# A two-layer transformer with routed mixtures on one core: each mixture's tokens routed sequence by sequence into fixed regions, and the second attention's output projection moved into that stage

## The diff under test

`project_out1`, `norm_and_gate`, `route`, `scatter_rows` and `shared_expert` become one block, `dispatch` (its shared-expert pieces in a class `Shared`), used for both mixtures.

- Each expert has a fixed region of 33 tiles in `x_rows`, so a token's row depends only on earlier tokens. A sequence's rows are known as soon as that sequence is ranked, and are scattered then. A running `base` for each expert carries over to the next sequence (`put`).
- Ranks and counts of a sequence come from one group of products with bfloat16 ones and zeros that accumulate in one bank (`rank`): 9 products for mixture 0, 17 for mixture 1.
- Instead of the whole of `x_rows`, one blank tile behind each expert's last row is written, at an address read from `tails`, and 7 spare tiles.
- The tiles of an expert are no longer consecutive in HBM, so SP reads the number of each tile from a table (`value_load` of `tile_source`) before its load. The number of expert tiles stays 39 and 71.
- The output projection of attention1 is done sequence by sequence inside the block, straight from `heads`, through one bank of PSUM for the turned halves and one for the products. The latter is the shared expert's.
- `xn` has two buffers for each choice, by sequence, where `xn_all` held all four.

The new order on PE, ACT, DVE, POOL and SP, cut to its core (`statistics`, `choose`, `put` and `tile_table` are the vector work of before on one sequence at a time):

```diff
+def dispatch(nc, kit, sem, tag, x, ident, eps, gate_dram, bias_dram, starts_dram, numbers_dram, choices, x_rows, w_loads,
+             weights, tile_expert, tile_source, xt_all, shared, heads, wo_dram):
...
+            @block.sync
+            def _(sp):
+                if heads is not None:
+                    sp.dma_start(wo[:], wo_dram).then_inc(wo_loaded, 16)
...
+                    sp.dma_start(to[:], frm).then_inc(w_loaded, 16)
+                sp.wait_ge(blank_made, 2)
+                sp.dma_start(x_rows[E * REGION:E * REGION + SPARE].rearrange("n p d -> p n d"), blank[:, E:, :])\
+                    .then_inc(cleared, 16)
+                sp.wait_ge(tails_done, 1)
+                for e in range(E):
+                    tail = sp.value_load(tails[0:1, e:e + 1], min_val=0, max_val=E * REGION * P - P)
+                    sp.dma_start(x_flat[bass.ds(tail, P), :], blank[:, e, :]).then_inc(cleared, 16)
...
+                for b in range(BATCH):
+                    pool.wait_ge(xn_done, (b + 1) * TILES)
+                    pool.wait_ge(numbered, (b + 1) * choices)
+                    pool.wait_ge(placed, b + 1)
+                    for c in range(choices):
+                        if c == 1:
+                            pool.wait_ge(doubled, b + 1)
+                        for t in range(TILES):
+                            entry = c * TILES + t
+                            nc.gpsimd.indirect_dma_start(
+                                out=x_flat, out_offset=bass.IndirectOffsetOnAxis(ap=rows_of[b][:, entry:entry + 1], axis=0),
+                                in_=xn[c][b % 2][:, t, :], in_offset=None).then_inc(scattered[b], 16)
+                for b in range(BATCH):
+                    pool.wait_ge(scattered[b], 16 * COLS)
...
+                def turn(b):
+                    pe.wait_ge(xn_done, (b + 1) * TILES)
+                    for half in range(2):
+                        of_x, of_heads = turns_before("x", b, half)
+                        ge(pe, xt_done, of_x)
+                        if of_heads:
+                            pe.wait_ge(heads_out, of_heads)
+                        for t in range(TILES // 2):
+                            mm = nc.tensor.transpose(turned[:, t * P:(t + 1) * P], xn[0][b % 2][:, half * (TILES // 2) + t, 0:D],
+                                                     ident[:])
+                        mm.then_inc(turn_done, 1)
+                def attention_out(b):
...
+                    for half in range(2):
+                        pe.wait_ge(heads_out, 2 * b + half + 1)
+                        ge(pe, attended, 2 * b + half)
+                        if b >= 2:
+                            ge(pe, shared.added, (b - 2) * BLOCKS)
+                        for t in range(TILES // 2):
+                            at = (half * (TILES // 2) + t) * P
+                            mm = nc.tensor.matmul(shared.y_ps[:, t * P:(t + 1) * P], heads_t[b % 2][:, at:at + P], wo[:],
+                                                  start=True, stop=True)
+                        mm.then_inc(y_done, 1)
...
+                def rank(b):
+                    pe.wait_ge(chosen, (b + 1) * choices)
+                    ge(pe, placed, b)
+                    o = one[b % 2]
+                    nc.tensor.matmul(rank_ps, below[:], o[:], start=True, stop=False)
+                    for s in range(1, COLS + 1):
+                        mm = nc.tensor.matmul(rank_ps[:, s:, :], full[:], o[:, 0:COLS + 1 - s, :],
+                                              start=False, stop=s == COLS)
+                    mm.then_inc(ranked, 1)
...
+                if heads is not None:
+                    attention_out(0)
+                    attention_out(1)
+                turn(0)
+                gating(0)
+                for b in range(BATCH):
+                    if b + 1 < BATCH:
+                        turn(b + 1)
+                    rank(b)
+                    if b + 1 < BATCH:
+                        gating(b + 1)
+                    if heads is not None and b + 2 < BATCH:
+                        attention_out(b + 2)
+                    if shared is not None:
+                        for n in range(b * BLOCKS, (b + 1) * BLOCKS):
+                            shared.pe_up(pe, n)
+                            if heads is not None:
+                                pe.wait_ge(attended, 2 * min(b + 3, BATCH))
+                            shared.pe_down(pe, n)
...
+                def turned_out(b):
+                    for half in range(2):
+                        at = b * SEQ + half * HALF
+                        act.wait_ge(turn_done, sum(turns_before("x", b, half)) + 1)
+                        nc.scalar.copy(xt[:, at:at + HALF], turned[:]).then_inc(xt_done, 1)
+                    if choices == 2:
+                        if b >= 2:
+                            act.wait_ge(scattered[b - 2], 16 * COLS)
+                        nc.scalar.copy(xn[1][b % 2][:, :, 0:D], xn[0][b % 2][:, :, 0:D]).then_inc(doubled, 1)
...
+                if heads is not None:
+                    heads_turned_out(0)
+                    heads_turned_out(1)
+                deviation(0)
+                deviation(1)
+                turned_out(0)
+                for b in range(BATCH):
+                    if b + 1 < BATCH:
+                        turned_out(b + 1)
+                    if b + 2 < BATCH:
+                        if heads is not None:
+                            heads_turned_out(b + 2)
+                        deviation(b + 2)
+                    if shared is not None:
+                        for n in range(b * BLOCKS, (b + 1) * BLOCKS):
+                            shared.act_up(act, n)
...
+                def statistics(b):
+                    ge(dve, std_done, b - 1)
+                    if heads is not None:
+                        attend(b)
+                        dve.wait_ge(attended, 2 * b + 2)
+                    for t in range(TILES):
...
+                def normed(b):
+                    dve.wait_ge(std_done, b + 1)
+                    V.reciprocal(rstd[b % 2][:], std[b % 2][:]).then_inc(rstd_done, 1)
+                    dve.wait_ge(rstd_done, b + 1)
+                    if b >= 2:
+                        dve.wait_ge(scattered[b - 2], 16 * COLS)
+                        if choices == 2:
+                            dve.wait_ge(doubled, b - 1)
+                    for t in range(TILES):
+                        V.tensor_scalar(xn[0][b % 2][:, t, 0:D], x[:, b * TILES + t, :], mv[b % 2][:, t, 0:1],
+                                        rstd[b % 2][:, t:t + 1], ALU.subtract, ALU.mult).then_inc(xn_done, 1)
...
+                statistics(0)
+                normed(0)
+                statistics(1)
...
+                for b in range(BATCH):
+                    if b + 1 < BATCH:
+                        normed(b + 1)
+                    choose(b)
+                    put(b)
+                    if b + 2 < BATCH:
+                        statistics(b + 2)
+                    if b == BATCH - 1:
+                        tile_table()
+                        if choices == 2:
+                            exponents()
+                    if shared is not None:
+                        for n in range(b * BLOCKS, (b + 1) * BLOCKS):
+                            shared.dve_up(dve, n)
+                            shared.dve_down(dve, n)
+                if choices == 2:
+                    shares()
```

The shared expert, and the tile loads:

```diff
+    def pe_up(self, pe, n):
+        nc = self.nc
+        if n == 0:
+            pe.wait_ge(self.loaded, 16 * len(self.loads))
+        for c in range(self.NC):
+            ge(pe, self.ht_done, (n - 1) * self.NC + c + 1)
+            rhs = self.xt_all[:, n * HALF:(n + 1) * HALF]
+            cols = slice(c * self.ROWS, (c + 1) * self.ROWS)
+            nc.tensor.matmul(self.h_ps[0:self.ROWS, c, :], self.w1[:, cols], rhs, start=True, stop=True)
+            nc.tensor.matmul(self.g_ps[0:self.ROWS, c, :], self.w3[:, cols], rhs, start=True, stop=True)\
+                .then_inc(self.h_done, 1)
+    def pe_down(self, pe, n):
+        nc = self.nc
+        pe.wait_ge(self.ht_done, (n + 1) * self.NC)
+        ge(pe, self.added, n)
+        for t in range(HALF // P):
...
+    def dve_up(self, dve, n):
+        ge(dve, self.y_done, n - 1)
...
+    def dve_down(self, dve, n):
+        dve.wait_ge(self.y_done, n + 1)
...
             if exists(n):
                 kit.ge_apart(sp, turn_done, n - XS + 1)
                 kit.ge_apart(sp, entry_done, n - XS + 1)
-                sp.dma_start(xs[q][:], of(x_rows, n)).then_inc(x_loaded[q], 16)
+                which = tile_source[0:1, n:n + 1] if isinstance(n, int) else tile_source[0:1, bass.ds(n, 1)]
+                tile = sp.value_load(which, min_val=0, max_val=x_rows.shape[0] - 1)
+                sp.dma_start(xs[q][:], of(x_rows, tile)).then_inc(x_loaded[q], 16)
```

714 lines of the change are left out of this document (279 added, 435 removed).

## What the kernel has to compute

```
x = x + attention0(layernorm(x))     # 16 heads of 64, tanh soft clamp, causal
x = x + mixture0(layernorm(x))       # 8 experts, argmax of 8 logits: one expert per token
x = x + attention1(layernorm(x))     # 16 heads of 8, latent k/v, rotary, mask by pages of 32; ends in `out @ wo`
x = x + mixture1(layernorm(x))       # 8 gated experts, the best 2 per token with softmax weights, plus a shared gated expert

mixture0:  logits = x @ gate_w.T + gate_b + expert_bias;  e = argmax(logits)
           y = relu(x @ w1[e] + b1[e]) @ w2[e] + b2[e]
mixture1:  scores = softmax(x @ gate_w.T);  w, e = top_k(scores, 2)
           y = sum over both of w * (silu(x @ w1[e]) * (x @ w3[e])) @ w2[e];   y += (silu(x @ sw1) * (x @ sw3)) @ sw2
```

## Where the time went without the edit

| | us |
|---|---|
| median of 3 runs (2193.76 to 2199.74) | 2194.21 |
| the profiled execution | 2195.16 |
| its span, first to last instruction | 2193.3 |
| mixture 0: `norm_and_gate` starts / `route` starts / last scatter / first expert tile load | 962.3 / 1008.3 / 1062.5 / 1067.8 |
| `project_out1` starts / `norm_and_gate` of mixture 1 starts | 1811.1 / 1835.0 |
| mixture 1: `route` starts / first scatter / last scatter / first expert tile load | 1884.1 / 1908.2 / 1989.5 / 1997.4 |

### Profiler output for the unedited kernel

The page is one execution under the profiler, slowest core; times in us unless marked ns, Lnnn a source line. Parts: engine busy times, 40 slices in busy tenths (PEclk is TensorE's granted clock), DMA queues, the critical chain, the costliest instruction groups (busy, mean ns, idle before and its releaser), DMA issues. The chain is left out here.

```text
span 2193.3 us, 39420 instructions
## 1 busy us (share of the span) xinstructions
PE 1771.5 (81%) x11300; PEld 1091.0 (50%) x11300; DVE 1399.6 (64%) x2744; ACT 1198.0 (55%) x1699; POOL 525.2 (24%) x824
## 2 busy tenths in 40 slices
PE   1499999999999999953483669999999994465993
PEld 1366666666666666632482223333333333345992
DVE  4266676667777666663255778887888845423665
ACT  1477777777777777720251416665666672122441
POOL 0111111111112211112544202222122121174441
PEclk9799999999999999975696859999999996587996
DMA  4666666666666666441112441222222205211224
GB/s 167 163 147 149 149 149 150 148 148 148 149 152 152 153 152 153 118 123 28 53 58 73 135 131 33 55 47 35 54 48 41 47 2 141 48 51 50 60 61 132
DMA packets 142263, 222.25 MB, mean 101 GB/s; under 512 B 21403, under 2 KB 91388, under 8 KB 141533
## 3 DMA queue, kind: packets, MB, share of 16 engines
q1 hardware_dynamic: 131430, 205.67, 39.1%
q0 software_dynamic: 6592, 13.56, 1.8%
q10 hardware_dynamic: 4160, 2.10, 0.3%
HBM read 80.43 MB, written 39.69 MB: 55 GB/s over the span
## 5 line engine op out<-in xcount | busy, mean ns | idle before, releaser
L1153 ACT ACTIVATE a_p<-a_score 128x1024 f32<-128x1024 f32 (+3 forms) x384 | 300.8, 810 | 217.1 <-PE a_score L1170 213.1
L1258 DVE TENSOR_REDUCE a_mx<-a_misc 128x1 f32<-128x512 f32 (+3 forms) x768 | 376.1, 549 | 59.2 <-PE a_misc L1201 34.2
L438 ACT ACTIVATE a_p<-a_score 128x1024 f32<-128x1024 f32 (+3 forms) x384 | 290.7, 810 | 182.6 <-PE a_score L464 179.5
L395 POOL TENSOR_SCALAR_AFFINE_SELECT a_p<-a_p 128x256 f32<-128x256 f32 x256 | 124.0, 514 | 719.3 <-ACT a_p L451 719.3
L464 PE MATMUL a_score<-a_q,a_kh 128*128 128x512 f32 (+3 forms) x768 | 274.8, 369 | 23.0 <-DMA a_q<-a_stage 19.5
L1198 PE MATMUL a_misc<-a_k,a_q 72*128 72x512 bf16 (+3 forms) x768 | 251.6, 348 | 49.4 <-DVE a_out L1335 22.2
L480 PE MATMUL a_out<-a_p,a_v 128*64 128x512 f32 (+3 forms) x1536 | 289.6, 498 | 0.0
L451 ACT ACTIVATE a_p<-a_p 128x2560 f32<-128x2560 f32 (+1 forms) x128 | 274.6, 2145 | 1.1
L464 PE MATMUL a_score<-a_q,a_kl 128*128 128x512 f32 (+3 forms) x768 | 254.8, 349 | 0.0
L1170 PE MATMUL a_score<-a_q,a_k 128*128 128x512 bf16 (+3 forms) x768 | 232.0, 329 | 1.6 <-ACT a_p L1153 1.3
L610 DVE TENSOR_TENSOR a_part<-a_part,a_p 128x1024 f32<-128x1024 f32 (+3 forms) x256 | 224.1, 875 | 8.4 <-ACT a_p L451 1.8
(11 more groups left out here) (212 smaller groups left out, 2814.2 us busy)
## 6 DMA issues: line engine op xcount, KB each, us to landing
a_kh<-a_stage SPq DMA_DIRECT2D x128, 256.0 KB, 4.2
a_kl<-a_stage SPq DMA_DIRECT2D x128, 256.0 KB, 4.8
a_q<-a_stage SPq DMA_DIRECT2D x128, 256.0 KB, 5.5
a_xt<-xt SPq DMA_DIRECT2D x32, 512.0 KB, 5.5
a_q<-qk_parts SPq DMA_DIRECT2D x144, 64.0 KB
a_k<-qk_parts SPq DMA_DIRECT2D x144, 64.0 KB
e_xs<-f_x_rows SPq DMA_DIRECT2D x110, 64.5 KB, 1.8
add_got<-f_y_entries SPq DMA_DIRECT2D x12, 512.0 KB, 5.6
```

The source lines that it names most:

```text
L395: last = nc.gpsimd.affine_select(out=blk, in_=blk, compare_op=ALU.is_ge, fill=0.0, base=0, pattern=[[0, 2], [1, P]], channel_multiplier=-1)
L438: nc.scalar.activation(chunk_of(prob[p], c), score_ps[:, c % 2, :, 0:width], ACT.Tanh, scale=scale / clamp).then_inc(tanh_done, 1)
L1153: nc.scalar.activation(prob[s % RING][:, :, 0:width], score_ps[:, s % 2, :, 0:width], ACT.Exp, scale=scale).then_inc(exp_done, 1)
L1258: nc.vector.tensor_reduce(m[c][:, h, t:t + 1], misc[:, bank, 0:keys], AX_X, ALU.max).then_inc(free, 1)
```

## A guess before measuring

Rows of stages where one engine works alone bound the touched part. Mixture 0 -20.3, mixture 1 -19.8, experts +1.8, tails +1.0 make -37.3 on 2195.2; forecast 2157 us, own range 2147 to 2168, 8 in 10 2138 to 2184.

## Measured

New time over old: 0.9785, so faster.

The changed kernel takes 2148.66 us (median of 9 runs, 2143.66 to 2165.68), the kernel before, beside it, 2196.68 us (median of 10). The ratio is 0.9785 with a 95% interval of 0.9762 to 0.9807: 2.15% faster. The profiled execution took 2146.62 us with a span of 2144.9. The forecast was 2157 us, the likeliest case's own range 2147 to 2168, the range for 8 in 10 2138 to 2184.

A forecast was written before the change was run, and what follows sets the result against it.

The forecast's parts named there:

- The order of the chain: Dispatch: landed scatters limit mixture 0, period 19.9 us; DVE and PE work between ranks limits mixture 1, period 37.0.
- third interval: Mixture 1, without projection and normalization: the last scatters start 28.1 us after the third rank.
- The rank products: PE's group ranking a sequence: 0.2 us per product, 1.8 us for 9 in mixture 0, 3.4 for 17 in mixture 1.
- Mixture 1's start: From the start of the old output projection to mixture 1's first scatter: 38.8 us.
- The landing: POOL's scatters: one has landed 1.4 us after its issue ends, and normalization two sequences later waits for it.
- Rival 1: Mixture 1's shared blocks: PE stays at 1.2 GHz, 26 us more in the chain, total 2183; chance 0.16.
- Rival 2: Both dispatches: overlap is complete and scatters alone set the time, some 60 us earlier, total 2098; chance 0.04.
- Rival 3: Expert tile loads: SP's table read sets the pace, slower; at 2.0 us, 71 on top, total 2228; chance 0.06.
- the forecast's 0.15: Expert tile loads: margin of SP's spare 1.35 us for each tile over the table read's upper price, 1.2.
- The port: DVE and POOL sharing SBUF: tile-table operations could hold up a stage's last scatters by up to 5 us, 2167 for both.
- The experts' starts: First expert load of each stage: late by one table read, 0.9 us twice, +1.8.
- both tails: End of mixture 1's stage: tile table and last two shared blocks end within some 3 us of the landing; 1 added.

The follow-up runs named there:

- Four buffers: Changed kernel with four normalized buffers for each choice in place of two, in both mixtures: 2129.91 us, ratio 0.9698.
- the shared blocks last: Changed kernel with two buffers, mixture 1's eight shared-expert blocks moved behind the last rank on PE, ACT and DVE: 2152.38 us, ratio 0.9803.
- six more groups: Changed kernel with each group of 9 or 17 rank products done three times in the same bank: 2150.79 us, ratio 0.9771.
- three reads: Changed kernel with SP reading each expert tile's table entry three times in place of once: 2197.68 us, ratio 0.9999.
- both edits: Changed kernel with four buffers for each choice and the eight shared blocks behind the last rank: 2111.93 us, ratio 0.9611.
- the built version: Changed kernel with four buffers, later second deviation, earlier projection addition, shared blocks in PE's idle times, tile table in pieces: 2098.98 us, ratio 0.9529.

## Review

### Why the prediction was right, and which steps were wrong

- **The order of the chain: right.** Waits for landed scatters in mixture 0 and for the shared blocks in mixture 1, with the distances 20, 20 and joined, and 37, 37 and 26. Measured 19.2, 18.7 and joined, and 34.0, 34.0 and 23.5. Four buffers and the shared blocks last took each limit away by itself, where the prediction had put it. (The terms of its third interval add up to 27.9 us and not 28.1; nothing hangs on it.)
- **The rank products: mis-sized, the step that failed most.** Taken at 0.2 us each, 1.8 and 3.4 for a group. PE's rows, and two of its weight loads (PEld) beside them:

```profile
982.12 0.27 PE L1597 MATMUL d_rank_ps<-d_one,d_below 128*128 128x72 bf16 x1
982.20 0.46 PE L1599 MATMUL d_rank_ps<-d_one,d_full 128*128 128x64 bf16 x8
...
1858.65 0.30 PE L1597 MATMUL d_rank_ps<-d_one,d_below 128*128 128x136 bf16 x1 [0.70 <-DVE d_one L1736]
1858.74 1.14 PE L1599 MATMUL d_rank_ps<-d_one,d_full 128*128 128x128 bf16 x16
...
1916.59 0.23 PE L1597 MATMUL d_rank_ps<-d_one,d_below 128*128 128x136 bf16 x1 [3.85 <-DVE d_one L1736]
1916.66 0.70 PE L1599 MATMUL d_rank_ps<-d_one,d_full 128*128 128x128 bf16 x16
```

```profile
982.12 0.44 PEld L1599 LDWEIGHTS d_rank_ps<-d_one,d_full 128*128 128x128 bf16 x8
...
1858.67 1.12 PEld L1599 LDWEIGHTS d_rank_ps<-d_one,d_full 128*128 128x128 bf16 x16
```

  From first start to last end they are 0.54 and 1.23 us, and 0.77 at full clock; all lie under the lower bounds of 0.9 and 1.7. The lower bound was one weight load's duration, 0.10, for every product. There is one for every product, but 8 of them fit into 0.44 us and 16 into 1.12: loads and products overlap their neighbours, and what counts is the distance of two starts, not the duration of one (0.10 to 0.15 for a load, 0.17 to 0.31 for a product). That distance goes with the columns: 0.107 us behind the product of 128 columns, 0.060 behind that of 64 and 0.026 behind that of 16 at 1.2 GHz (on average 0.04 in mixture 0's group and 0.06 in mixture 1's). By the forecast's own sum this is 3 x 1.3 us of mixture 0 and 3 x 2.2 + 2.6 of mixture 1: 13 of the 18 us by which the two stages were better than forecast. That the ranks stand in the chain is measured in mixture 0, where six more groups made the stage 2.0 us longer; in mixture 1 the moving clock covers it.
- **Mixture 1's start: 34.0 against 38.8.** 2.2 of it is the rank. Some 1.9 is a clock that rose early. The second half of the first projection, in the changed kernel and then in the one with four buffers:

```profile
1801.71 1.13 PE L1581 MATMUL es_y<-d_wo,d_heads_t 128*128 128x128 f32 x8 [0.87 <-DVE x L1689]
```

```profile
1781.36 2.05 PE L1581 MATMUL es_y<-d_wo,d_heads_t 128*128 128x128 f32 x8 [0.87 <-DVE x L1687]
```

  Five traces have the same code up to the first scatter. The two in which the clock rose 7 us after the stage's start (the changed kernel and the one with three reads) have their first scatter at 34.0 us, the three in which it stayed at 1.2 GHz (four buffers, blocks last, both edits) at 35.8 to 35.9. The same code varies further on too: the kernel with three reads starts its scatters at 34.0 us and still needed 148.1, as its first distance is 35.7: the clock fell back for the first pair of sequence 0's second shared block (1.92 and 1.76 us for products that take 1.02).
- **The landing: 1.4 us taken, 1.8 found** (the last scatter of the first group was issued by 994.7, the normalization starts at 996.57); for the second group it was 1.6.
- **Rival 1, half clock in the shared blocks: refuted.** PE's rows of the first block:

```profile
1836.59 1.91 PE L1376 MATMUL es_h<-f_xt_all,es_w 128*96 128x512 f32 x2
1838.30 1.30 PE L1377 MATMUL es_g<-f_xt_all,es_w 128*96 128x512 f32 x2
1839.43 1.02 PE L1376 MATMUL es_h<-f_xt_all,es_w 128*96 128x512 f32 x2
```

  The first pair starts at 1.2 GHz and the second runs at 2.4, as in the forecast's sum. A small part of the rival is real: one pair at 1.2 GHz in the kernel with three reads, as said above, and, behind the last rank and outside the chain of the scatters, a block's down products that took 3.75 us and not 2.02.
- **Rival 2, complete overlap: refuted** by POOL's gaps. Its time, 2098, is where the built version came out (2098.98), with scatters nearly without gaps. That the two agree to 1 us is luck in part: the rival has stages of 61.2 and 119.6 us, the built version 58.1 and 114.8.
- **Rival 3, the table read: refuted at one read, confirmed as a mechanism at three.** A read with its steps costs SP 0.58 us for each tile (139.4 us of waits before, 76.1 after, 110 tiles), not 0.9, and 0.69 us of spare are left, so the margin was wider than the forecast's 0.15. Two readings behind that 0.15 were off. The spare was taken from one of SP's two groups of waits, 117.4 us over 87 tiles; with the other, below, it is 1.27 us for each of 110 tiles, not 1.35. And the 0.81 us of DVE that priced the read ended, by its own row, when PE's `e_g` was done: it bounds a read from above and isn't its price. The Trainium skill, DMA: Bandwidth & Descriptors, section "Latency and other measured facts", puts the floor of such a read at about 0.6 us; the two traces agree with 0.58.

```profile
SPq L31 <- DVE e_entry L1811: 22.0, 14, 4.3
```

- **The port: little of it.** In the changed kernel 96 scatters took 0.952 to 1.252 us, median 0.958, and those of before 0.954 to 1.150 with the same median. The one of 1.252 runs beside the tile table, for which the forecast had reckoned with up to 5 us for each stage:

```profile
1031.42 0.48 DVE L1771 TENSOR_TENSOR d_passed<-d_starts,d_ends 1x320 f32<-1x320 f32 x1
1031.48 1.25 POOL L1542 DMA_INDIRECT f_x_rows<-d_xn,d_rows_of  x1 [0.30 <-issue]
```

  Across the traces one such scatter for each mixture, or none, takes up to 1.52 us, 0.6 above the others. In the changed kernel no scatter runs beside a normalization, since the order keeps them apart; with four buffers, both edits and the built version 25 do, at 0.954 to 1.038 us. The Trainium skill, SBUF - State Buffer, section "SBUF: two separate sides", has descriptor making on POOL locked out while DVE runs an operation in a two-port mode. Which of these vector operations take the port was not tried.
- **The experts' starts: 1.9 and 2.1 us later in this trace, where 0.9 each and 1.0 for both tails were taken.** Over the traces with the same reads (eight in mixture 0; six in mixture 1, those whose stage ends with its scatters) they average 1.3 and 1.5 us more than the three of before, together 2.8, as forecast. The second tile's load now lands 1.1 to 1.5 us behind the first; its table read stands between.
- **The total came nearer than its parts, and that is luck.** The profiled execution is 11 us below the forecast's 2157.9. 18 us more gain than forecast lie in the two stages, and 2 more in the experts; against them stand 1 us at the experts' starts and 7.6 in stages that the change leaves alone, where averages over all traces show 3.6. The medians are 48.0 us apart, with 5 us to either side, and the changed parts alone give 54; less those 3.6 it is 50, inside the interval. Whether the change has a share in the 3.6 stays open.

### What to carry to other kernels

When work is cut into pieces so that two engines overlap, write down for each piece what stands ahead of it on every engine and how deep its buffers are; with a period of 34 us and 20 us of scatters in it, it was the order, not POOL, that set the end, and four buffers with a reordered filling gave as much again as the change. A new wait should be searched for behind the one taken away: four buffers alone left mixture 1 as it was, the later shared blocks alone made it longer, both together took 11 us off the blocks' end and 27 off the scatters'. And a group of products must be priced by the distance of its starts, since the duration of one, load or product, holds its neighbours' time too.

### What the runs showed of the hardware

- In the rank groups bfloat16 products follow one another, each with its load of the same weights, at a distance that goes with the columns: at 1.2 GHz 0.107 us for 128, 0.060 for 64, 0.026 for 16, and at 2.4 GHz 0.056 for 128, while each load by itself lasts 0.10 to 0.15 us.
- More work on PE can cost less than its price: behind two of the tripled rank groups of mixture 1 the clock stood at 2.4 GHz earlier, and a gate of 3.56 us took 1.93 and 2.22.
- The same attention code was granted 0.95 to 1.00 of full clock in the stretches of 100 us shown, with PE 94 to 96% busy, and differently in each execution: three traces of it took 636.0, 644.7 and 641.2 us, with 551.5, 559.5 and 556.3 us of PE.
- An SP table read of one number costs 0.58 us, and three in a row cost three times that (2 x 0.58 us beyond the spare of 0.69 predict 50 us for 110 tiles, 49 were measured).
- Indexed DMAs of 128 rows are issued 1.262 us apart, beside vector work as alone: 32 of them took 40.3 us before the change and with four buffers. One took 0.95 to 0.97 us, but for the first of each mixture (1.15 and 1.02 us, before as after) and one beside the tile table (1.25, and up to 1.52 in other traces).
